# A sparse cross-attention and top-1 expert layer: TensorE's unread matmuls removed from steps and prologue, and the last steps re-ordered

**Profiler page.** The page is one execution under the profiler, slowest core; times in us unless marked ns, Lnnn a source line. Parts: engine busy times, 40 slices in busy tenths (PEclk is TensorE's granted clock), DMA queues, the critical chain, the costliest instruction groups (busy, mean ns, idle before and its releaser), DMA issues.

```text
span 290.7 us, 7250 instructions
## 1 busy us (share of the span) xinstructions
PE 260.9 (90%) x1946; PEld 190.7 (66%) x1968; DVE 223.9 (77%) x1452; ACT 159.1 (55%) x509; POOL 152.5 (52%) x140
## 2 busy tenths in 40 slices
PE   6686999999999999999999989999998878969990
PEld 2352757566574766566574746698988768859990
DVE  4998799999999999999988999989997124313330
ACT  2355358656544445665444444578786646546650
POOL 4385424445443534445353425347798424877883
PEclk9799799999999999999999999999999997999996
DMA  7899700000000000000000007786594701999920
GB/s 214 301 395 369 280 10 3 19 2 22 18 3 18 5 19 1 22 9 13 18 3 19 1 23 228 243 265 160 136 324 139 189 18 18 263 342 344 298 25 0
DMA packets 20063, 34.75 MB, mean 120 GB/s; under 512 B 4400, under 2 KB 13360, under 8 KB 20016
## 3 DMA queue, kind: packets, MB, share of 16 engines
q1 hardware_dynamic: 14320, 31.51, 32.1%
q0 software_dynamic: 4832, 2.13, 5.0%
q10 hardware_dynamic: 864, 0.59, 0.7%
HBM read 21.60 MB, written 13.53 MB: 121 GB/s over the span
## 4 chain that ended last, share of the span: by engine, by line
DVE 43%; PE 21%; issue 17%; POOL 6%; ACT 4%; DMA 3%; DVEq 2%; POOLq 1%; ACTq 0%; SPq 0%
DVE ranks L820 26%; POOL out L454 6%; DVE drop L969 4%; PE ps_att L1218 3%; PE ps_h L1132 3%; DVE row_max L815 2%; PE ps_yx L1138 2%; PE ps_s L1105 2%; DMA xs_ring<-xs 2%; PE ps_p L1188 2%; DVE cross L955 2%; DVE top_mark L828 2%; PE ps_p L1064 2%; DVE limit L960 2%; DMA x_all<-in_x 1%
## 5 line engine op out<-in xcount | busy, mean ns | idle before, releaser
L1064 PE MATMUL ps_p<-warm_bf 128*128 128x512 bf16 x322 | 77.6, 379 | 0.9 <-issue 0.2
L473 POOL TENSOR_TENSOR rest<-pairs,top_mark 128x512 f32<-128x512 f32 x32 | 37.8, 1183 | 42.1 <-DVE top_mark L828 42.1
L820 DVE MAX8 ranks<-pairs 128x8 f32<-128x32 f32 x512 | 50.5, 174 | 7.8 <-issue 7.6
L454 POOL DMA_INDIRECT out<-y_sb,xs_ring x30 | 47.8, 1595 | 11.6 <-issue 11.0
L1064 PEld LDWEIGHTS ps_p<-warm_bf 128*128 128x128 bf16 x336 | 31.1, 98 | 32.1 <-issue 1.7
L820 DVE MAX8 ranks<-rest 128x8 f32<-128x32 f32 x512 | 50.5, 177 | 0.2 <-issue 0.2
L445 POOL DMA_INDIRECT xs<-rows,slot_now x16 | 16.5, 1032 | 50.4 <-ACT rows L642 41.2
L465 POOL TENSOR_TENSOR z_sb<-s_sb,row_max 128x1024 f32<-128x1024 f32 x16 | 30.4, 1901 | 15.1 <-DVE chosen L920 15.1
L1218 PEld LDWEIGHTS ps_att<-vb,p_t 128*128 128x128 f32 x256 | 30.5, 192 | 1.3
L603 ACT ACTIVATE p_t<-ps_p 128x1024 f32<-128x1024 f32 x16 | 16.4, 1023 | 25.1 <-PE ps_p L1189 25.1
L1218 PE MATMUL ps_att<-vb,p_t 128*128 128x18 f32 x256 | 29.9, 260 | 0.0
(11 more groups left out here) (159 smaller groups left out, 501.8 us busy)
## 6 DMA issues: line engine op xcount, KB each, us to landing
w_ring<-in_w SPq DMA_DIRECT2D x30, 578.0 KB, 5.0
xs<-blank SPq DMA_DIRECT2D x1, 5200.0 KB, 15.9
xs<-blank SPq DMA_DIRECT2D x1, 3120.0 KB, 25.0
xs_ring<-xs SPq DMA_DIRECT2D x27, 65.0 KB, 3.4
out<-x SPq DMA_DIRECT2D x16, 64.0 KB, 1.6
xs<-blank SPq DMA_DIRECT2D x2, 455.0 KB, 20.4
x_all<-in_x SPq DMA_DIRECT2D x1, 768.0 KB, 6.8
out<-y_sb,xs_ring POOLq DMA_INDIRECT x30, 5.4
```

The lines of the kernel that those rows point to most:

```text
L454: nc.gpsimd.indirect_dma_start(t["out"], bass.IndirectOffsetOnAxis(xs_ring[:, u.row_slot, PLACE:PLACE + 1].bitcast(U32), 0), y_sb[:, u.tur ...
L473: nc.gpsimd.tensor_tensor(rest[:, rows, :], pairs[:, par, rows, :], top_mark[:, rows, :], ALU.subtract).then_inc(removed, 1)
L820: last = nc.vector.max(ranks[:, g, 8 * r:8 * r + 8], src[:, g, :])
L1064: nc.tensor.matmul(bank, warm_bf[:, 0:P], warm_bf[:], start=True, stop=True)
```

**Starting point.**

- time, median of 3 (lowest to highest): 296.79 us (293.62 to 298.14)
- the profiled execution's own time: 292.66 us
- its span: 290.7 us
- TensorE busy: 260.9 us, 90%
- VectorE busy: 223.9 us, 77%
- ScalarE busy: 159.1 us, 55%
- GpSimd busy: 152.5 us, 52%
- unread matmuls into `ps_p` (`keep_warm`): 322, 77.6 us busy
- chain that ended last: VectorE 43%, TensorE 21%, issue 17%, GpSimd 6%
- mean granted TensorE clock: 0.975 of 2.4 GHz

**Computes.**

```python
def xattn(x, ctx, Wq, bq, Wk, bk, Wv, bv, Wo, bo):        # x 8x256x128, ctx 8x64x128, 16 heads of 8
    scores = einsum('bhsd,bhnd->bhsn', Q, K) / sqrt(8)
    topk_scores, topk_indices = top_k(scores, 32)          # 32 of 64 keys
    return (softmax(topk_scores) @ V[topk_indices]) @ Wo.T + bo

def ffn(x, w_router, w1, b1, w2, b2):                      # 8 experts, 128 -> 512 -> 128
    probs = softmax(x @ w_router)
    sel = argmax(probs)                                    # one expert for each token
    return probs[sel] * (relu(x @ w1[sel] + b1[sel]) @ w2[sel] + b2[sel])

x = x + tanh(g_xattn) * xattn(layernorm(x), ctx, ...)
x = x + tanh(g_ffn) * ffn(layernorm(x), ...)
```

**Change tried.** It sets the numbers of unread matmuls in the steps and in the prologue to zero (`IDLE_LOAD`, before the first matmul, and `IDLE_LAST`, at the end of the drain, stay; with `IDLE_CT` zero the three calls of the prologue issue none). It puts the count of the last step ahead of its expert units, makes the router's logits ahead of a unit's hidden layer, puts the last tile's attention ahead of units in the drain, and loads weights and rows in another order in the second chunk.

```diff
-AHEAD = (2, 4)
+AHEAD = (2, 2)
...
-IDLE_DROP, IDLE_EXP, IDLE_CN, IDLE_CT = (8, 3), 2, 6, 1
+IDLE_DROP, IDLE_EXP, IDLE_CN, IDLE_CT = (0, 0), 0, 0, 0
 IDLE_LAST = 4
-IDLE_STEP = 14
+IDLE_STEP, IDLE_COUNTED = 0, 0
 IDLE_LOAD = 10
...
@@ sync
             rows_landed(1)
-            for u in last[FIRST_ROWS:AHEAD[1]]:
-                load_rows(u)
             for u in last[AHEAD[1]:]:
                 blk = block_of(sp, u)
-                load_rows(u, blk)
+                if u.j >= FIRST_ROWS:
+                    load_rows(u, blk)
                 load_weights(u, blk)
@@ gpsimd, drain
+                rsqrt_second(TILES - 1)
                 scatter(TILES - 2)
-                rsqrt_second(TILES - 1)
@@ scalar: own_values is split, x1 in own_values, the variance in own_variance
@@ scalar, step
                 if has(k, 1):
                     own_values(k - 1)
+                if k == TILES - 1:
+                    count_squared(k)
+                if has(k, 1):
+                    own_variance(k - 1)
...
-                count_squared(k)
+                if k < TILES - 1:
+                    count_squared(k)
@@ scalar, drain
+                exponentials(a)
                 unit_hidden(u[0])
                 normalise_own(r)
-                exponentials(a)
                 router_rows(r)
+                context(a)
+                router_exponentials(r)
                 unit_hidden(u[1])
-                router_exponentials(r)
-                context(a)
+                own_values(a)
+                own_variance(a)
                 unit_hidden(u[2])
-                own_values(a)
-                slot_and_share(r)
                 normalise_own(a)
                 router_rows(a)
                 group_rows(TILES + 1)
+                slot_and_share(r)
@@ vector, drain
+                context(a)
+                unit_out(u[0])
                 route(r)
-                context(a)
                 own_share(r)
                 slots(r)
-                unit_out(u[0])
@@ vector, prologue
             mean_of(0)
+            dve.wait_ge(rsq1, 1)
+            normalise(0)
             dve.wait_ge(x_group, 16)
...
-            dve.wait_ge(rsq1, 1)
-            normalise(0)
@@ tensor, step
-                beside_hidden(k, 1)
                 if rou:
                     logits(r)
+                beside_hidden(k, 1)
...
+                if k == TILES - 1:
+                    count_dropped(k)
                 beside_out(k, 1)
                 if not att:
                     pe.wait_ge(found, 4 * k + 3)
-                if not m:
-                    keep_warm(IDLE_STEP - 7 * (k in FRONT_STEP), first_p if att else ps_att[:])
+                    keep_warm(IDLE_STEP + IDLE_COUNTED, ps_att[:])
+                elif not m and k not in FRONT_STEP:
+                    keep_warm(IDLE_STEP, first_p)
                 if k not in BESIDE and k + 1 in BESIDE:
                     group_rows(k + 1)
-                count_dropped(k)
+                if k < TILES - 1:
+                    count_dropped(k)
@@ tensor, drain
+                probabilities(a, 0)
                 unit_hidden(u[0], u_t[0], u_done)
-                probabilities(a, 0)
+                values(a)
                 own_rows(r)
+                late_out(u[0])
+                context_rows(a)
+                logits(r)
                 unit_hidden(u[1], u_t[1], u_done)
-                logits(r)
-                late_out(u[0])
-                values(a)
-                rank(r)
-                unit_hidden(u[2], u_t[2], u_done)
-                context_rows(a)
                 output(a)
                 group_rows(TILES + 1)
+                unit_hidden(u[2], u_t[2], u_done)
+                rank(r)
```

More of the change, by code:

```diff
@@ L627, in own_values, with own_variance @@
                 nc.scalar.activation(x1[:, k, :], ps_o, ACT.Copy, accum_out=sum2[:]).then_inc(x1_ready, 1)
+            def own_variance(k):
                 act.wait_ge(x1_ready, k + 1)
@@ L1271, in step @@
                     pe.wait_ge(found, 4 * k + 3)
-                if not m:
-                    keep_warm(IDLE_STEP - 7 * (k in FRONT_STEP), first_p if att else ps_att[:])
+                    keep_warm(IDLE_STEP + IDLE_COUNTED, ps_att[:])
+                elif not m and k not in FRONT_STEP:
+                    keep_warm(IDLE_STEP, first_p)
                 if k not in BESIDE and k + 1 in BESIDE:
                     group_rows(k + 1)
-                count_dropped(k)
+                if k < TILES - 1:
+                    count_dropped(k)
+                if att and not m:
+                    keep_warm(IDLE_COUNTED, first_p)
                 beside_out(k, 2)
@@ L1283, in drain @@
                 u_done, v_done, w_done = groups(TILES), groups(TILES + 1), groups(TILES + 2)
+                probabilities(a, 0)
                 unit_hidden(u[0], u_t[0], u_done)
-                probabilities(a, 0)
+                values(a)
                 own_rows(r)
+                late_out(u[0])
+                context_rows(a)
+                logits(r)
                 unit_hidden(u[1], u_t[1], u_done)
-                logits(r)
-                late_out(u[0])
-                values(a)
-                rank(r)
-                unit_hidden(u[2], u_t[2], u_done)
-                context_rows(a)
                 output(a)
                 group_rows(TILES + 1)
+                unit_hidden(u[2], u_t[2], u_done)
+                rank(r)
                 late_out(u[1])
                 unit_hidden(u[3], u_t[3], u_done)
+                own_rows(a)
                 late_out(u[2])
-                own_rows(a)
                 logits(a)
@@ L1323, in _ @@
             front_queries(0)
+            keep_warm(2 * IDLE_CT, ps_att[:])
             scores(0)
```

**Estimate beforehand.** The prediction took VectorE to bound steps 2 to 12, about 13 us each. Stall +17.6 us, end of step 12 -3, tail about -4 and prologue -1 summed to +9.6 us: 306.5 us forecast, range 290 to 319.

**Effect.** New time over old: 1.0318, so slower.

| | before | after |
|---|---|---|
| median of 4 runs each (lowest to highest) | 295.21 us (292.87 to 298.14) | 301.0 us (299.23 to 303.14) |
| ratio, 95% interval | | 1.0318 (1.0255 to 1.0382) |
| the profiled execution's own time | 292.66 us | 300.69 us |
| its span | 290.7 us | 298.7 us |
| TensorE busy | 260.9 us, 90% | 217.1 us, 73% |

The ratios and their intervals count only fast executions, while the medians and ranges count all of them, also slow ones such as the 298.14 us here, and the 884.41 and 646.29 us further on. The quotient of the two medians is 1.020 (1.025 without the 298.14 us).

What follows compares the result with a forecast made beforehand.

Steps and rivals of the forecast that it cites:

- A pause ahead of the probabilities in each step brings the work behind it to half clock: Every VectorE-bound step: TensorE, nearly idle some 5 us until the check of ties, then runs at 1.2 GHz.
- It is the clock that costs: Every VectorE-bound step: at half clock scores take 2.01 us instead of 1.06, transposes come 0.32 us apart instead of 0.17.
- VectorE stands 1.6 us in each of 11 steps, +17.6 us: VectorE-bound steps 2 to 12: VectorE waits for the late router's logits, whose maximum had about 0.6 us to spare; +17.6 us.
- the logits 2.2 us later: Each VectorE-bound step: the router's logits, behind slowed transposes and scores, come 2.2 us later.
- -3 us, since 14 of the matmuls lie on the chain at the end of step 12: End of step 12, where TensorE takes over: removing fourteen unread matmuls with 3.0 us on the chain gains 3 us.
- The tail gives -4, the prologue -1: Tail: earlier check of ties, no scatter wait, last tile's attention overtaking expert units, together about -4 us; prologue -1.
- The sum: +9.6 us forecast: Whole kernel: VectorE's stall of +17.6 us against gains of 3, 4 and 1 us; slower by over 2%: 0.65.

**Why the prediction was right in direction, and near in size by errors that cancelled.**

The main cause: the removed matmuls, read by nobody, kept TensorE's clock up. Without them the engine's real work in nearly every step runs at 1.2 GHz from its first matmul on, and VectorE, which sets the length of a step, stands for it. That work is, in this order, eight transposes of one tile's probabilities, the scores of another tile, and the logits of the router, which VectorE waits for. With the matmuls put back the re-ordered kernel took 290.55 us (ratio 0.9877 to before) against 301.0 us (1.0318) without; with them taken out and nothing re-ordered it took 306.42 us (1.0407). So the removal costs 4.1 to 4.5%, and the re-ordering gives back 1.2%.

- **"A pause ahead of the probabilities in each step brings the work behind it to half clock": right in what it costs, not in where the clock falls.** The mean of steps 3 to 11 went from 1.00 to 0.65. The pause is there (0.04 and 0.00 us busy in two successive windows of one us), and the windows of the transposes show 0.50. But in nine of the ten steps 3 to 12 the clock had already fallen, 2.3 to 2.6 us before VectorE starts the tile's mask, between one tile's values (probabilities times values) and its output, where some of the removed matmuls had stood. With those alone put back (303.42 us) it stayed up through the pause and fell with the transposes, and the steps took the same 13.69 us: the pause is enough by itself. By the Trainium skill, page "TensorE: Matmul & The Clock Gate", section "HAM oscillation — how this bites in real kernels", matmuls that follow a long enough wait for a DMA start at the low clock again, in every round of the loop. Here the wait is for VectorE's check, and this trace agrees, with 0.50 granted to the transposes of step after step.
- **"It is the clock that costs": shown.** With the same number of matmuls in the same places but 8 columns wide, the transposes stayed at 38.4 us and the time at 301.52 us. With nine wide ones beside the work and none in the pause the steps stayed at 13.69 us (303.42 us).
- **"VectorE stands 1.6 us in each of 11 steps, +17.6 us": mis-sized.** A step is 0.74 us longer in steps 3 to 11 (13.70 against 12.96 with the filling back) and 1.65 us in step 12; the eleven steps 2 to 12 cost 9.2 us. The forecast had the logits 2.2 us later, with the half clock lasting through all scores, and did not count that the transposes also waited for the filling ahead of them. On the mean of steps 3 to 11 the transposes began 4.2 us after the start of the mask instead of 4.8, so 0.6 us sooner, and from there to the logits it took 1.5 us longer, as the clock was back within the scores, 3.3 to 3.9 us after the first transpose. So the logits came 0.86 us later (8.50 us after the start of the mask instead of 7.65). In step 12 the clock took 4.8 us to come back, the scores took 2.05 us and VectorE stood 1.56 us: there the forecast fits.
- **"-3 us, since 14 of the matmuls lie on the chain at the end of step 12": wrong.** Where TensorE was at full clock, with these 14 in place, steps 13 to 15 took 39.38 us; without them, 39.77 us. In the kernel that has eight behind each count and none of the 14, the first transpose of step 13 came 4.5 us after the start of the mask instead of 5.4, but the expert unit ahead of it took 2.04 us instead of 1.13 and the transposes came 0.32 us apart, and steps 13 to 15 took 39.68 us. The 3 us were real on the chain and were given back by the clock that they had held.
- **"The tail gives -4, the prologue -1": too much.** With the filling back the part behind tile 15's mask took 66.35 instead of 68.55 us, -2.2. The last tile's scatter starts 21.42 us behind its mask instead of 22.61; part of that can be the clock, which in the kernel before was at half from 241.8 to 245.2 us, and here was not. Some 1.2 us more came in step 1 (13.01 instead of 14.19 us), where the clock stayed up this time (1.00 instead of 0.88); whether the new order or chance held it is open. The prologue's order itself gave nothing there: the first mask starts at 24.14 us instead of 24.06.
- **The sum: +9.6 us forecast, 8.0 us between the profiled executions and 5.8 us between the medians (301.0 against the 306.5 forecast).** That it came near is luck. A stall taken 8.4 us too long was offset by gains that were taken too large, by 3 us and by 1.6, and by costs left out: 1.3 us in step 1, 1.0 in the tail and 0.4 in steps 13 to 15 (the first mask, 0.4 us sooner, goes the other way). The 1.0 us in the tail is no cost of the filling that the traces show: with it and without it the last tile's scatter starts 21.4 us behind the mask, but its DMA is on the chain for 4.44 us without and 2.98 us with it, and the kernel with eight matmuls behind each count, which has none in the tail either, took 65.81 us there. Why the DMA took longer is open.

VectorE's own order shows a side effect. With the logits ahead of the expert unit its wait for them fell from 7.1 to 0.2 us. Of the 7.1 us, 1.5 stood in steps 13 and 14, yet steps 13 to 15 last 39.39 us as before (39.38): taking that wait away did not shorten them. The other 5.6 us stood in the drain.

**What to carry to other kernels.**

Before taking out work that nobody reads, look in the granted clock at what the engine does next: here TensorE was off the critical path at full clock and came onto it at half. Put such filling where the engine would idle, and see what stands behind it: 8 matmuls behind the count won back 6.9 of 11.4 us, while 22, with 14 of them ahead of the count, made the kernel slower (ratio 1.0478) than none at all (1.0318), since the clock had fallen before the 14 began. With the filling beside the work there too, so that the 14 ran at full clock, they held up little: VectorE's idle time ahead of the maxima behind its check was 7.7 us in all, against 4.9 us without filling and 22.5 us in the slow kernel. A chain's share of such filling is no gain in itself; count with it what the work behind it would cost at 1.2 GHz. And the mean clock is no measure of the loss: steps 3 to 11 took as long at a mean of 0.87 as at 0.65.

**What the runs showed of the hardware.**

The clock fell sooner than forecast, behind idle times of about one us. In the kernel after, TensorE was busy 0.69 and 0.45 us in two successive us, idle for 0.87 us at a stretch, and the second of them has a mean clock of 0.57. With filling in the pause alone, it was busy 0.20 and 0.33 us in two successive us, and the next showed 0.65 and then 0.50, though the engine was busy for 0.94 and 1.00 of them. By the Trainium skill, page "TensorE: Matmul & The Clock Gate", section "A second HAM failure mode: psum-queue depth-cycling", short idles between groups of matmuls can be enough to make the clock go down and up; this trace agrees, with those rows.

The return is not prompt and varies under the same work: 3.5 us after the first transpose in step 10, 4.8 in step 12. With eight filling matmuls behind each count it came, in steps 3 to 12, between 2.6 us after the first transpose and 1.1 us before it. So the same kernel had steps of 12.5 and of 14.8 us.

A 512-column matmul of the filling came every 0.22 us at full clock (14 in 3.02 us). In the 14 that took 4.38 us the clock was at half at first, and there the weights of one were loaded every 0.43 us (at 109.74, 110.17 and 110.60 us).
